# Entry to the graph stage: an earlier load of the first masked row, a fourth sigmoid in parts, and twenty transposes on TensorE

## The diff under test

Three edits. SyncE waits for the stores of `msk` buffer 0 and issues the load of the first masked row (`adjt[:, 0]`) ahead of the store of `f2row`, where it did so after the loads of `f2b` and `wmlp`. Unit 3 of the first tile goes through GpSimd in two parts like the other three; its maximum on VectorE stays whole and waits for both. TensorE makes 20 transposes of `ident` into a free bank before it waits for the first unit.

```diff
@@ sync
             rows(T - 2, 0, False)
+            sp.wait_ge(adjm_out[0], 16 * (T // 2))
+            sp.dma_start(adjt[:, 0], adjm_dram[0:P, :]).then_inc(adjm_in[0], 16)
             sp.wait_ge(f2row_ready, 1)
             sp.dma_start(f2_dram[:].rearrange("h (t p) -> (h t) p", p=P), f2row[:]).then_inc(f2_moved, 16)
...
                 sp.dma_start(wmlp[:, n], w.rearrange("(c p) d -> p c d", p=P)).then_inc(wmlp_in, 16)
-            sp.wait_ge(adjm_out[0], 16 * (T // 2))
-            sp.dma_start(adjt[:, 0], adjm_dram[0:P, :]).then_inc(adjm_in[0], 16)
@@ gpsimd
-            for h in range(IN_PARTS):
+            for h in range(H):
                 sigmoid_part(h, EARLY, tanh_early, h + 1, sig_early)
...
             negate_max(0, 0, 1)
-
-            pool.wait_ge(hmax_ready, IN_PARTS)
-            sigmoid(0, 0, 3, False)
+            sigmoid_part(3, LATE, tanh_ready, H, sig_ready)
             for h in range(2, H):
@@ tensor
+            pe.wait_ge(xw_copied, 2 * T - 1)
+            keep_warm(20, bank[4])
             pe.wait_ge(tanh_ready, H)
@@ vector
             dve.wait_ge(xw_copied, 2 * T)
+            dve.wait_ge(sig_early, H)
             tile_d(0, 0, first=True)
```

## The computation

```python
h = jnp.maximum(_layernorm(x, axis=-1), 0.0)
x = x + _L0_gnn_ref(h, adj, adj, ...)      # softmax(q @ k.T * scale + adj + adj) @ v
h = jnp.maximum(_layernorm(x, axis=-1), 0.0)
# graph stage, per head: Xh is h cut into 4 heads of 64
Xw = jnp.einsum('hnd,hde->hne', Xh, W)
f1 = jnp.einsum('hnd,hd->hn', Xw, V[:, 0, :, 0])
f2 = jnp.einsum('hnd,hd->hn', Xw, V[:, 1, :, 0])
sig = jax.nn.sigmoid(f1[:, :, None] + f2[:, None, :])
att = _masked_softmax(adj[None] * sig, (adj != 0)[None])
Xa = jnp.einsum('hij,hjd->hid', att, Xw)
# batch norm, MLP, att @ emb, W, elu, MLP; then x + result
```

## The kernel as it stood

| | |
|---|---|
| median of 3 runs | 726.0 us |
| profiled execution | 727.57 us, its span 725.8 us |
| busy: PE, DVE, ACT, POOL | 93%, 78%, 60%, 24% of the span |
| stores of `msk` to `adjm_dram` | 1024 KB, median 4.8 us from issue to landing |
| loads of `adjt` from `adjm_dram` | 1024 KB, median 7.3 us |
| load of `f2b` | 3072 KB, 9.9 us |
| granted clock of TensorE, 268 to 274 us | 0.59 |
| the same, 280 to 286 and 286 to 292 us | 0.73 and 0.70 |
| the same, 292 to 298 us | 1.00 |
| ScalarE busy, 312 to 330 us | 18.00 of 18 us |

### Its profile

One profiled execution on the slowest core, in us unless ns is written; L12 is line 12 of the kernel. 1 busy time (PEld: TensorE's weight loads), 2 busy tenths in 40 slices (PEclk: granted clock), 3 DMA queues, 4 the chain that ended last, 5 costly groups with the idle time before them and its releaser, 6 DMA issues.

```text
span 725.8 us, 17893 instructions
## 1 busy us (share of the span) xinstructions
PE 674.0 (93%) x7181; PEld 602.1 (83%) x7181; DVE 564.0 (78%) x952; ACT 435.5 (60%) x564; POOL 170.6 (24%) x187
## 2 busy tenths in 40 slices
PE   8999999999999957999899999899999999999995
PEld 7878888888888846888788888788887699999994
DVE  4869888888888869999999999999995934333335
ACT  4733433433434578999999999999994502211212
POOL 1610000000000044444544444544430000000000
PEclk9999999999999997999999999999999999999999
DMA  6106353353353674777777777778638099999993
GB/s 216 76 0 233 116 200 148 119 197 146 123 200 140 255 274 168 291 312 290 312 302 312 302 308 308 306 297 315 267 121 346 0 374 424 427 425 424 424 400 126
DMA packets 30436, 181.90 MB, mean 251 GB/s; under 512 B 3569, under 2 KB 9121, under 8 KB 9633
## 3 DMA queue, kind: packets, MB, share of 16 engines
q1 hardware_dynamic: 30368, 180.93, 63.8%
HBM read 101.20 MB, written 79.72 MB: 249 GB/s over the span
## 4 chain that ended last, share of the span: by engine, by line
PE 44%; issue 25%; ACT 21%; DVE 6%; DMA 2%; POOL 1%; SPq 0%; POOLq 0%; DVEq 0%; ACTq 0%
PE banks L994 11%; PE banks L1021 11%; ACT eb L770 10%; PE banks L1127 10%; ACT eb_more L770 5%; PE banks L1140 4%; PE banks L1003 3%; ACT att L778 2%; ACT eb L765 2%; DMA adjt<-adjm_dram 2%; PE banks L980 1%; ACT eb_more L765 1%; PE banks L1035 1%; PE banks L976 1%; DVE ob L1806 1%
## 5 line engine op out<-in xcount | busy, mean ns | idle before, releaser
L1140 PE MATMUL banks<-att,xw 128*64 128x128 f32 x1920 | 119.6, 278 | 0.0
L1140 PEld LDWEIGHTS banks<-att,xw 128*64 128x64 f32 x1920 | 105.1, 138 | 10.2 <-issue 10.0
L1127 PE MATMUL banks<-ident,eb 128*128 128x128 f32 x704 | 89.7, 282 | 23.6 <-ACT eb L770 16.4
L1127 PEld LDWEIGHTS banks<-ident,eb 128*128 128x128 f32 x704 | 78.6, 144 | 34.3 <-ACT eb L770 26.4
L1567 DVE COPY att<-banks 128x1536 f32<-128x1536 f32 x60 | 104.9, 1749 | 2.4 <-PE banks L1127 2.4
L1021 PE MATMUL banks<-vhl,att_hl 128*128 128x512 f32 (+1 forms) x512 | 102.1, 346 | 2.1 <-DVE att_hl L1417 1.6
L1264 PE MATMUL banks<-place,emb 128*64 128x128 f32 x1792 | 100.8, 273 | 1.0 <-DMA place<-att_dram 1.0
L1264 PEld LDWEIGHTS banks<-place,emb 128*64 128x64 f32 x1792 | 98.3, 137 | 1.5 <-DMA place<-att_dram 1.5
L1556 DVE CUSTOM_DVE_ANT_0 eb<-eb,adjt 128x2048 f32<-128x2048 f32 x41 | 99.4, 2425 | 0.0
L994 PE MATMUL banks<-khl,qcur 128*128 128x512 f32 x384 | 95.5, 398 | 1.6 <-DVE qhl L1343 1.6
L675 ACT ACTIVATE att_hl<-banks 128x512 fp32r<-128x512 f32 x64 | 38.2, 599 | 95.9 <-PE banks L1003 94.7
(11 more groups left out here) (177 smaller groups left out, 936.3 us busy)
## 6 DMA issues: line engine op xcount, KB each, us to landing
att_dram<-att SPq DMA_DIRECT2D x56, 1024.0 KB, 4.7
place<-att_dram SPq DMA_DIRECT2D x28, 2048.0 KB, 18.8
adjt<-in_adj SPq DMA_DIRECT2D x16, 1024.0 KB, 6.7
adjm_dram<-msk SPq DMA_DIRECT2D x16, 1024.0 KB, 4.8
adjt<-adjm_dram SPq DMA_DIRECT2D x16, 1024.0 KB, 7.3
f2b<-f_dram SPq DMA_DIRECT2D x1, 3072.0 KB, 9.9
x_sb<-in_x SPq DMA_DIRECT2D x4, 512.0 KB, 6.1
x_dram<-x_sb SPq DMA_DIRECT2D x1, 2048.0 KB, 7.2
```

Source lines behind the costliest of these rows:

```text
L1127: last = pe.transpose(bank[n][:, t * P:(t + 1) * P], slot(m, h)[:, j * P:(j + 1) * P], ident[:])
L1140: last = pe.matmul(bank[4 + KC * b + c][m * E:(m + 1) * E, 0:P], xw[:, j, h * E:(h + 1) * E], att_of(i)[:, h, j * P:(j + 1) * P], start=(j ...
```

## Expected

Past the seam ScalarE was taken to set the pace (18.00 of 18 us busy). The early load's 3.2 us lost less 2.3 us given back made 0.9 us slower: 726.9 us, range 724.6 to 729.0.

## Timing with the edit

The edit hardly moved the run time (+0.45%).

| | before | after |
|---|---|---|
| median of 15 runs each | 727.08 us | 729.4 us |
| lowest to highest | 724.78 to 728.44 us | 728.43 to 732.67 us |
| ratio, 95% interval | | 1.0045 (1.0034 to 1.0057) |
| profiled execution, its span | 727.57 us, 725.8 us | 728.55 us, 726.8 us |

The ratio is 3.3 us (2.5 to 4.1) of 727. The medians differ by 2.3 us only, the means by 3.2: of the 15 runs of the kernel before 7 lie at 724.8 to 726.1 us and 8 at 727.1 to 728.4, so its median is the lowest run of the upper group. The text goes by the ratio. What is fixed and what is chance between executions is a question for the experiments.

The account below looks back on a forecast made before the run.

Parts of the forecast that it names:

- 3.2 us lost by the early load of the masked row: At the seam: first tanh 4.9 us later, less 1.7 us for the removed wait, so the chain moves 3.2 us later.
- give-back of 2.3 us: Fourth unit: VectorE's maximum loses 1.5 us, first transposes run at a higher clock; at most 2.86 us, counted as 2.3.
- the size of the hold-up: SyncE's queue: f2row store at about 244 instead of 239.38, first tanh 4.3 to 6 us later, say 4.9.
- the wait that it removes: VectorE's first maximum, at 259.00, is held by the masked row's load; sigmoid ready at 257.33, so 1.7 us saved.
- a shift past the seam reaches the end of the attention whole: Past the seam ScalarE sets the pace, 18.00 of 18 us busy; a shift in its first exp should reach the end whole.
- TensorE's products keep their time: Dense stage: ScalarE's remaining work stands behind the first tanh, so the seam's chain moves with it, 3.2 us later.
- the 2.86 us: ScalarE's stall at 290.51, taken as the most that the other two parts together can take away.

## Review

### Why the prediction was right on the mechanism and wrong on the time

The measured outcome is 3.3 us slower (2.5 to 4.1; the medians are 729.4 and 727.08 us). The forecast was 0.9 us slower, within 0.2%, with 726.9 us in a range up to 729.0. It was a sum of two terms: 3.2 us lost by the early load of the masked row, and 2.3 us given back by the other two parts, the fourth sigmoid in two pieces and the 20 transposes. With the early load alone the kernel was 3.6 us slower, about as forecast; the other two parts alone gained 0.2 us. **The step that failed is the give-back of 2.3 us.**

**The main cause is the one forecast: the masked row's load, put ahead of the 24 KB store of f2row, holds that store back.** SyncE issues in order and now waits there for a store of the masked adjacency. With the early load alone the kernel took 730.35 us, 3.6 us more than before (2.3 to 5.1); with all of the change but the f2row store put back ahead of the wait and the load it took 726.6 us, ratio 0.9995. The other two parts alone gave 0.9997.

**Right: the size of the hold-up.** The store was forecast to leave about 4.6 us late and the first tanh to move by 4.9 us; they moved by 4.2 and 4.75 us. The store of 24 KB again stood behind a transfer of 1 MB and took 4.6 us to land.

**Right: the wait that it removes.** VectorE's first maximum no longer waits 1.9 us for the masked row; the forecast took 1.7 us of that off the delay, which left 3.2 us. From the first tanh to the first exp the kernel before takes 16.35 us and the kernel with the early load alone 14.79, so that the first exp came 3.2 us later there.

**Right: that a shift past the seam reaches the end of the attention whole.** With the early load alone the first exp came 3.2 us and the last copy of the graph attention 3.1 us later than in the first trace of before.

**Wrong in one trace of two: that TensorE's products keep their time.** "4.9 - 1.7 = 3.2 us later" took TensorE's times from the trace before. In the trace of the whole change ScalarE's late start left TensorE idle for 3.23 us, the granted clock fell (0.61 between 262 and 268 us, 1.00 before), and the last 16 products of the dense stage took 5.19 us instead of 3.3. The first exp came 4.2 us later. With the early load alone the gap was as long, the clock 0.74 and the products 4.61 us, and the first exp kept to the forecast. So this term, which the sum did not have, was 1.0 us in one execution and about nothing in the other. With 26 extra transposes in that gap the products took 3.4 us, and the kernel was 2.3 us slower than before (1.0 to 3.6) instead of 3.3 (2.5 to 4.1); the intervals overlap, so a gain in time is not shown. The Trainium skill, "TensorE: Matmul & The Clock Gate", Part 1, says that the array's default state is the throttled one and that activity releases it; the trace of the whole change agrees, with 1.00 from 250 to 256 us, ahead of the gap, and 0.61 from 262 to 268 us, behind it.

**Wrong: the give-back, forecast at 2.3 us.** Timed alone, the two parts gained 0.2 us (between a loss of 1.1 and a gain of 1.6), and on top of the early load 0.3 us (3.6 against 3.3). What they were to do did happen in the traces: the fourth unit's maximum, no longer beside a sigmoid of GpSimd, went from 3.78 to 2.28 us, and ScalarE's stall ahead of that unit's copy went from 2.86 to 0.23 us. The Trainium skill, "SBUF — State Buffer", section "SBUF: two separate sides", calls the port pair of VectorE and GpSimd an exclusive lock, where the later one, here a VectorE operation with two inputs in SBUF, waits for the whole instruction of the first. The trace agrees: VectorE started 0.29 us after a GpSimd operation of 1.93 us and took 1.5 us longer than without one.

A part of the error is that the 2.86 us were read from one trace. A second trace of the same kernel, maybe from another chip, has 1.63 us, and how low TensorE's clock is in those 20 us differs between the two. The Trainium skill, "TensorE: Matmul & The Clock Gate", Part 1, says that the number of slow matmuls at a kernel's start varies between runs of one kernel. Here the clock in the middle of the kernel, from 286 to 292 us, was 0.70 in one execution and 0.87 in the other. That can't be all of it: the trace of the early load alone has a stall of 2.71 us again, with the clock at 0.50 there.

**The sum again.** Against the second trace of before, the first exp is 4.0 us later (274.42 - 270.38) and the stall 1.4 us shorter (1.63 - 0.23). That makes 2.6 us; the last copy of the graph attention, 551.90 against 549.21 us, says 2.7, which lies inside the measured 2.5 to 4.1. Against the first trace the same copy says 1.5 us, which does not. That one pair fits and the other doesn't does not show which trace of before is the usual one.

**Left open: why the time doesn't show what the traces show.** From the first exp to the last copy of the attention the three traces without the other two parts take 280.2, 278.8 and 280.1 us, the five traces with them 277.1 to 277.6 us. That is 1.3 to 3 us, where the timed gain is 0.2 us and 1.6 at most. One of the two executions traced with these parts alone gave 1.6 us back at the end of the kernel, at a wait for stored attention of 1.83 us instead of 0.27 us; the other took 1.7 us less than its kernel's median. Whether an earlier finish of the attention makes that wait more frequent, or whether it is chance, two traces can't say.

### What to carry to other kernels

A wait in a queue that issues in order is paid by everything behind it: before a load is moved ahead of a small store, look at what hangs on that store, here a 3 MB load and through it the last ScalarE work of the stage. When a change delays one engine by some microseconds, add the price of the idle gap on TensorE, whose next group ran 1.9 us longer here in one execution and 1.3 us in another. A gain that is read from a stall beside a low clock needs a second trace, and best a timing of that part alone, before it goes into a sum; here the stall was 2.86 us in one execution and 1.63 in another, and the part that removes it gained 0.2 us.

### What the runs showed of the hardware that was not expected

- Twenty-six transposes of the identity in a gap of 3.2 us kept the clock at 1.00 (256 to 268 us) and delayed nothing on TensorE, which still waited 0.81 us for ScalarE after them.
- Twenty transposes at 272.33 us did less: in the trace of the whole change the next transposes still took 3.47 us for 16 (3.39 before), at a clock of 0.74 from 274 to 280 us; with the earlier gap filled as well, the windows from 274 to 292 us stood at 1.00, behind one of 0.72 from 268 to 274 us.
- With a load of 1 MB issued 0.5 us ahead of it, the load of 3 MB took 12.1 us to land instead of 9.9 (one trace). Behind the 3 MB load, as in the kernel before, it is the 1 MB load that is slow: 13.1 us instead of 4.8.
- Executions of one kernel spread over 3 to 5 us. The traces show three places of 1 us and more: the first 20 us (2.9 us once, where the eight transposes at about 9 us took 1.95 us instead of 1.07), the stall at the seam (1.2 us) and the last waits for stored attention (1.6 us).
